# KAN basis by sigmoid instead of tanh, first gathers within the routing, and 16-bit one-hot tables with the pairs innermost

### Which function is being tuned?

```python
def _rswaf(x, grid):                       # grid: 8 points, INV_DENOM = 0.5
    t = jnp.tanh((x[..., None] - grid) * INV_DENOM)
    return 1.0 - t * t
def _L0_ffn_ref(hidden_states, gate_W, ...):
    probs = jax.nn.softmax(x @ gate_W, axis=-1)           # x: 2048 x 128
    rw, sel = jax.lax.top_k(probs, TOP_K)                 # 2 of 8 experts
    rw = rw / rw.sum(axis=-1, keepdims=True)
    ...
    h = gelu(jnp.einsum('th,ehf->etf', x, mlp_W1) + mlp_b1[:, None, :])       # F = 512
    mlp_out = jnp.einsum('etf,efh->eth', h, mlp_W2) + mlp_b2[:, None, :]
    h0 = _layernorm(x[None], kan_ln_g0[:, None, :], kan_ln_b0[:, None, :])
    basis0 = _rswaf(h0, grid).reshape(E2, T, H * G)
    z = jnp.einsum('eti,eio->eto', basis0, kan_sl_W0) + kan_sl_b0[:, None, :] # 256 wide
    h1 = _layernorm(z, kan_ln_g1[:, None, :], kan_ln_b1[:, None, :])
    basis1 = _rswaf(h1, grid).reshape(E2, T, F2 * G)
    kan_out = jnp.einsum('eti,eio->eto', basis1, kan_sl_W1) + kan_sl_b1[:, None, :]
    ...
x = x + 0.5 * _L0_ffn_ref(_layernorm(x, axis=-1), ...)
x = x + _L0_attn_ref(_layernorm(x, axis=-1), ...)
x = x + 0.5 * _L0_ffn_ref(_layernorm(x, axis=-1), ...)
```

### Which lines change?

Six things are done. The basis is `(s - 1) * s` of a sigmoid `s` (that is, `-(1 - tanh²)/4`), the factor `-4` is put in where z and y are taken, and the column sums go. `in_slot`, `in_row` and `numbers` have the 32 pairs of a token innermost, and all operands that make them are 16 bits wide. `rows_of` is made directly after the 32 matmuls, ahead of the expert tables and the weights, with fewer steps. GpSimd issues the first three gathers within `route`, and SyncE no longer waits at its end for the stores of `x_rows`. In the first layer the MLP weights are loaded first, and the attention weights within `moe_blocks`, one transfer after another. In `moe_blocks` the addition of the MLP's first bias, and the first KAN block's basis, stand elsewhere in VectorE's order, and ScalarE loads the sigmoid's table at the start of a layer and ahead of the KAN blocks.

```diff
@@ constants
-    k.pair_no = sb("pair_no", [P, TOPK * NT])
+    k.pair_no = sb("pair_no", [P, TOPK * NT], F16)
+    k.lane_of = sb("lane_of", [P, P, NT], F16)
@@ route
-        row_f = sb("row_f", [P, TOPK, NT])
-        slot_f = sb("slot_f", [P, TOPK, NT])
-        in_row = sb("in_row", [P, TOPK * NT, P], F16)
-        in_slot = sb("in_slot", [P, TOPK * NT, NS], F16)
-        numbers = sb("numbers", [P, TOPK * NT, 2, NS], F16)
+        row_f = sb("row_f", [P, TOPK, NT], F16)
+        slot_f = sb("slot_f", [P, TOPK, NT], F16)
+        in_row = sb("in_row", [P, P, TOPK * NT], F16)
+        in_slot = sb("in_slot", [P, NS, TOPK * NT], F16)
+        numbers = sb("numbers", [P, 2, NS, TOPK * NT], F16)
...
-                if n == 0:
-                    dve.wait_ge(k.kan_loaded[0], 16 * 2)
-                    by_rows = k.kan_w1[:, 0].rearrange("p c g o -> p (c g) o")
...
-                    dve.sem_inc(folded, 1)
...
-                nc.vector.tensor_tensor(in_slot[:], bc(slot_f[:].rearrange("p j t -> p (j t)"), 2, NS),
-                                        bc(k.lane_no[:, 0:NS], 1, TOPK * NT), ALU.is_equal).then_inc(in_slot_ready, 1)
+                for j in range(TOPK):
+                    last = nc.vector.tensor_tensor(in_slot[:, :, j * NT:(j + 1) * NT], bc(slot_f[:, j], 1, NS),
+                                                   k.lane_of[:, 0:NS], ALU.is_equal)
+                last.then_inc(in_slot_ready, 1)
                 dve.wait_ge(in_slot_ready, 1)
-                nc.vector.tensor_tensor(numbers[:, :, 0], in_slot[:], bc(k.pair_no[:], 2, NS),
+                nc.vector.tensor_tensor(numbers[:, 0], in_slot[:], bc(k.pair_no[:], 1, NS),
                                         ALU.mult).then_inc(numbers_ready, 1)
                 for j in range(TOPK):
-                    nc.vector.tensor_tensor(in_row[:, j * NT:(j + 1) * NT], bc(row_f[:, j], 2, P),
-                                            bc(k.lane_no[:], 1, NT), ALU.is_equal).then_inc(in_row_ready, 1)
+                    pairs = slice(j * NT, (j + 1) * NT)
+                    nc.vector.tensor_tensor(in_row[:, :, pairs], bc(row_f[:, j], 1, P), k.lane_of[:],
+                                            ALU.is_equal).then_inc(in_row_ready, 1)
...
+                mlp_blocks = dve.value_load(k.n_mlp[0:1, 0:1], min_val=0, max_val=MAXB)
...
+                dve.wait_ge(found_ready, 1)
+                link(nc.vector.tensor_copy(found[:], found_ps[:]))
...
+                link(nc.vector.tensor_tensor(k.rows_of[:, 0:NS, 0], token[:], kan_rows[:], ALU.add))
+                dve.sem_inc(rows_ready, 1)
+                nc.vector.tensor_copy(k.rows_first[:], k.rows_of[:, bass.ds(at_first, 3), 0:1]).then_inc(rows_ready, 1)
...
@@ route, SyncE
-                if n == 0:
-                    load_kan(sp, k, a, n, 0)
-                    load_kan(sp, k, a, n, 1)
-                else:
-                    load_mlps(sp, k, a, n)
-                    load_kan(sp, k, a, n, 0)
+                load_mlps(sp, k, a, n)
+                if n == 0:
                     load_shared(sp, k, a)
+                load_kan(sp, k, a, n, 0)
...
-                if n == 0:
-                    load_kan(sp, k, a, n, 3)
-                    load_mlps(sp, k, a, n)
-                    load_attention(sp, s, a)
-                else:
-                    load_kan(sp, k, a, n, 2)
-                    load_kan(sp, k, a, n, 3)
-                sp.wait_ge(k.rows_in_dram[n], 32)
+                load_kan(sp, k, a, n, 2)
+                load_kan(sp, k, a, n, 3)
@@ route, GpSimd (the same gathers go from the head of moe_blocks)
+                pool.wait_ge(k.rows_in_dram[n], 32)
+                pool.wait_ge(rows_ready, 1)
+                gather(k.m_x_in[0], k.rows_of[:, 1, 0:1], k.m_loaded[0])
+                pool.wait_ge(rows_ready, 2)
+                gather(k.k_x_in, k.rows_first[:, 0], k.k_loaded)
+                gather(k.m_x_in[1], k.rows_of[:, 2, 0:1], k.m_loaded[1])
@@ route, TensorE: column_sums(0) to column_sums(3) go
-                        last = nc.tensor.matmul(found_ps[:], in_row[:, v], numbers[:, v], start=(v == 0),
+                        last = nc.tensor.matmul(found_ps[:], in_row[:, :, v], numbers[:, :, :, v], start=(v == 0),
@@ moe_blocks, VectorE
-                    nc.vector.tensor_tensor(basis1[:, part], tanh1[:, part], tanh1[:, part],
-                                            ALU.mult).then_inc(basis1_ready, 1)
+                    nc.vector.scalar_tensor_tensor(basis1[:, part], sig1[:, part], 1.0, sig1[:, part], ALU.subtract,
+                                                   ALU.mult).then_inc(basis1_ready, 1)
...
-                    nc.vector.tensor_tensor(z[:], k.kan_b0[:, bass.ds(e, 1)], z_ps, ALU.subtract).then_inc(z_ready, 1)
+                    nc.vector.scalar_tensor_tensor(z[:], z_ps, -4.0, k.kan_b0[:, bass.ds(e, 1)].rearrange("p o f -> p (o f)"),
+                                                   ALU.mult, ALU.add).then_inc(z_ready, 1)
...
+                m_take_z(1, mlp_experts(dve, 1, 1)[0])
+                hills0(0, 0)
+                hills0(0, 1)
                 with dve.Fori(0, pairs) as ii:
                     e_pair = mlp_experts(dve, 2 * ii, 4)
                     for u in range(2):
                         i = 2 * ii + u
-                        dve.wait_ge(m_z_done, i + 1)
-                        nc.vector.tensor_tensor(m_z[:], m_z_ps[:], k.mlp_b1[:, bass.ds(e_pair[u + 1], 1)],
-                                                ALU.add).then_inc(m_z_ready, 1)
                         dve.wait_ge(m_turned, i + 2)
                         nc.vector.tensor_copy(m_xT[:], m_xT_ps[:, 0:P]).then_inc(m_xT_ready, 1)
                         m_take_y(i, u, e_pair[u])
+                        m_take_z(i + 2, e_pair[u + 2])
@@ moe_blocks, ScalarE
-                        ins = nc.scalar.activation(tanh1[:, g], h1T[:], ACT.Tanh, bias=float(-0.5 * GRID[g]),
-                                                   scale=0.5)
+                        ins = nc.scalar.activation(sig1[:, g], h1T[:], ACT.Sigmoid, bias=float(-GRID[g]))
...
-                act.preload_act_table(ACT.Gelu)
+                act.preload_act_table(ACT.Sigmoid)
...
+                act.preload_act_table(ACT.Sigmoid)
                 act.wait_ge(basis0_ready, H0)
@@ moe_blocks, SyncE
+                if out is None:
+                    sp.wait_ge(m_turned, 1)
+                    load_attention(sp, s, a)
```

More of the change, by code:

```diff
@@ L81, in constants @@
     k.part_i = sb("part_i", [P, 3], I32)
-    k.N_CONST = 12
+    k.N_CONST = 13
 def make_constants(pool, k):
@@ L135, in moe_weights @@
 def moe_weights(nc, k, ctx, n):
-    sb = lambda name, shape: ctx.enter_context(nc.sbuf_tensor(f"{name}_{n}", shape, F32))
+    sb = lambda name, shape, dt=F32: ctx.enter_context(nc.sbuf_tensor(f"{name}_{n}", shape, dt))
+    k.m_x_in = [sb(f"m_x_in{u}", [P, C]) for u in range(2)]
+    k.k_x_in = sb("k_x_in", [P, C])
+    k.rows_first = sb("k_rows_first", [P, 3, 1], I32)
+    k.m_loaded = [k.sem(f"m_loaded{u}_{n}") for u in range(2)]
+    k.k_loaded = k.sem(f"k_loaded_{n}")
     k.kan_w0 = sb("kan_w0", [P, E2, G, F2])
@@ L385, in _ @@
-                nc.vector.tensor_copy(k.n_mlp[:], blocks_up_to[:, E2 - 1:E2])
+                    pairs = slice(j * NT, (j + 1) * NT)
+                    nc.vector.tensor_tensor(in_row[:, :, pairs], bc(row_f[:, j], 1, P), k.lane_of[:],
+                                            ALU.is_equal).then_inc(in_row_ready, 1)
+                link(nc.vector.tensor_copy(k.n_mlp[:], blocks_up_to[:, E2 - 1:E2]))
+                nc.vector.tensor_scalar(kan_rows[:], k.slot_no[:], blocks_up_to[:, E2 - 1:E2], float(T),
+                                        ALU.is_ge, ALU.mult)
@@ new lines, in _ @@
+                mlp_blocks = dve.value_load(k.n_mlp[0:1, 0:1], min_val=0, max_val=MAXB)
+                at_first = nc.s_assert_within(mlp_blocks + 2, 0, NQ - 3, skip_runtime_bounds_check_because=BOUND)
+                dve.wait_ge(found_ready, 1)
+                link(nc.vector.tensor_copy(found[:], found_ps[:]))
+                nc.vector.scalar_tensor_tensor(spare[:], found[:, 1], 0.0, k.spare_row[:], ALU.is_equal, ALU.mult)
+                link(nc.vector.scalar_tensor_tensor(code[:], found[:, 0], float(P), found[:, 1], ALU.mult, ALU.add))
@@ new lines, in _ @@
+                link(nc.vector.tensor_scalar(code[:], code[:], -1.0, 0.0, ALU.add, ALU.max))
+                nc.vector.tensor_scalar(token[:], code[:], float(T), -float(T), ALU.is_ge, ALU.mult)
+                link(nc.vector.tensor_tensor(kan_rows[:], code[:], kan_rows[:], ALU.add))
+                link(nc.vector.tensor_tensor(k.rows_of[:, 0:NS, 0], token[:], kan_rows[:], ALU.add))
+                dve.sem_inc(rows_ready, 1)
+                nc.vector.tensor_copy(k.rows_first[:], k.rows_of[:, bass.ds(at_first, 3), 0:1]).then_inc(rows_ready, 1)
@@ L386, in _ @@
```

(123 more changed lines are left out.)

69 lines of the change are left out of this document (18 added, 51 removed).

### What did one profiled run look like?

How to read it: one execution, slowest core, us unless ns; L and a number is a source line. 1 busy time by engine, 2 the same in 40 slices (tenths; PEclk the granted TensorE clock), 3 DMA queues, 4 the chain that set the end, 5 groups by cost and what they waited for, 6 DMA issues and landing times. The chain is left out here.

```text
span 742.9 us, 18487 instructions
## 1 busy us (share of the span) xinstructions
PE 588.7 (79%) x6151; PEld 482.2 (65%) x6152; DVE 467.4 (63%) x1183; ACT 269.6 (36%) x762; POOL 249.4 (34%) x315
## 2 busy tenths in 40 slices
PE   5684998999999718777799949952599799999970
PEld 5572666988888714556588835652366588888860
DVE  6851445878877669699233374558244477778854
ACT  2202223545544403810455612240232255445520
POOL 4003775333433425630000020120477634333420
PEclk9997999999999978876799988955799999999996
DMA  9993111000000040000000000079311100000005
GB/s 305 355 266 102 53 49 34 14 14 14 20 16 14 14 121 2 4 2 12 12 5 4 4 0 1 1 265 361 152 53 49 35 12 18 18 14 14 18 15 173
DMA packets 40816, 48.96 MB, mean 66 GB/s; under 512 B 7232, under 2 KB 33184, under 8 KB 39232
## 3 DMA queue, kind: packets, MB, share of 16 engines
q1 hardware_dynamic: 31616, 36.08, 15.2%
q0 software_dynamic: 4928, 10.10, 4.8%
q10 hardware_dynamic: 4224, 2.10, 0.9%
HBM read 38.05 MB, written 10.22 MB: 65 GB/s over the span
## 5 line engine op out<-in xcount | busy, mean ns | idle before, releaser
L1010 ACT ACTIVATE k_tanh<-k_h1T 128x256 f32<-128x256 f32 x264 | 84.4, 402 | 143.2 <-DVE k_h1T L907 143.2
L810 PEld LDWEIGHTS k_y_ps<-kan_w,k_basis 128*128 128x128 f32 x1056 | 122.9, 192 | 7.2 <-issue 5.6
L810 PE MATMUL k_y_ps<-kan_w,k_basis 128*128 x1056 | 123.4, 275 | 5.1 <-DVE k_basis L883 5.1
L800 PE MATMUL k_z_ps<-kan_w,k_basis 128*128 x528 | 124.6, 390 | 0.0
L800 PEld LDWEIGHTS k_z_ps<-kan_w,k_basis 128*128 128x128 f32 x528 | 99.4, 193 | 15.9 <-issue 0.8
L883 DVE TENSOR_TENSOR k_basis<-k_tanh 128x512 f32<-128x512 f32 x132 | 85.7, 691 | 10.8 <-ACT k_tanh L1010 10.7
L671 POOL DMA_INDIRECT y_rows<-k_y,k_rows_out x33 | 42.3, 1282 | 100.8 <-DVE k_y L914 98.1
L1002 ACT ACTIVATE k_tanh<-k_h0T 128x128 f32<-128x128 f32 x264 | 55.9, 294 | 17.7 <-DVE k_h0T L871 17.6
L933 DVE TENSOR_TENSOR m_z<-m_z_ps,mlp_b 128x512 f32<-128x512 f32 x38 | 26.3, 692 | 40.9 <-PE m_z_ps L779 40.0
L1483 DVE TENSOR_REDUCE p_minus_max<-p_ps 128x6 f32<-128x960 f32 (+1 forms) x44 | 46.2, 1120 | 6.5 <-PE p_ps L1400 5.1
L1519 ACT ACTIVATE got<-p_ps 128x960 f32<-128x960 f32 (+1 forms) x44 | 39.3, 944 | 27.6 <-PE p_ps L1435 27.6
(11 more groups left out here) (236 smaller groups left out, 981.7 us busy)
## 6 DMA issues: line engine op xcount, KB each, us to landing
kan_w<-in_L_ffn_kan_sl_W_dram SPq DMA_DIRECT2D x16, 1024.0 KB, 11.0
x_rows<-got SPq DMA_DIRECT2D x4, 1024.0 KB, 11.9
mlp_w<-in_L_ffn_mlp_W_dram SPq DMA_DIRECT2D x2, 1024.0 KB, 7.8
mlp_w<-in_L_ffn_mlp_W_dram SPq DMA_DIRECT2D x8, 256.0 KB, 7.0
mlp_b<-in_L_ffn_mlp_b_dram SPq DMA_DIRECT2D x2, 1024.0 KB, 7.8
got<-y_rows SPq DMA_DIRECT2D x8, 256.0 KB, 4.8
got<-y_rows ACTq DMA_DIRECT2D x8, 256.0 KB, 5.1
xs<-in_L_attn_x_dram SPq DMA_DIRECT2D x4, 256.0 KB, 3.6
```

The costliest lines, as they stand in the source:

```text
L800: last = nc.tensor.matmul(z_ps, basis0[:, g], k.kan_w0[:, bass.ds(e, 1), g], start=(g == 0), stop=(g == G - 1))
L810: last = nc.tensor.matmul(y_ps, basis1[:, g, c], k.kan_w1[:, bass.ds(e, 1), c, g], start=(g == 0 and c == 0), stop=(g == G - 1 and c == F2 ...
L1010: ins = nc.scalar.activation(tanh1[:, g], h1T[:], ACT.Tanh, bias=float(-0.5 * GRID[g]), scale=0.5)
```

### How fast was the old version?

| | before |
|---|---|
| median of 3 runs | 749.8 us |
| profiled execution: time, span | 744.77 us, 742.9 us |
| busy: PE, DVE, ACT, POOL | 588.7, 467.4, 269.6, 249.4 us |
| granted TensorE clock, mean | 0.903 |
| DMA: packets, bytes | 40816, 48.96 MB |

### What did the forecast say?

The prediction took the kernel as bound by a chain ending with each routing's first gather, later by the MLP and KAN round. Its terms, 17.5 + 4.5 + 1.5 - 2.5 = 21 us, gave 728.5 us, between 719 and 739.

### Did it help?

The kernel now needs 2.5% less time.

| | before | after |
|---|---|---|
| median | 748.27 us (4 runs, 746.11 to 750.38) | 727.38 us (4 runs, 723.78 to 732.84) |
| ratio, 95% interval | | 0.9745 (0.9699 to 0.9791) |
| profiled execution: time, span | 744.77, 742.9 us | 732.84, 731.0 us |
| busy: PE, DVE, ACT, POOL | 588.7, 467.4, 269.6, 249.4 us | 577.0, 455.7, 274.2, 251.5 us |
| granted TensorE clock, mean | 0.903 | 0.900 |

The account below looks back on a forecast made before the run.

Parts of the forecast that it names:

- the first gathered rows: First routing: gather issued at 39 us, landing 8.7 us later at about 47.5, 17.5 us earlier than before.
- the first step that failed: First routing: column sums hold TensorE and the engines' meeting until 54.8 us; without them, gather follows known rows and their store.
- The second routing: Layer 2's routing: 4.5 us gained, not 7, since the store of the rows lands only near 517 us.
- The tables that the term rested on: Second routing: two tables of 4.49 us together and two 1.69 us operations take half with 16-bit operands, saving 3.9 us.
- The operations of the KAN round: KAN blocks: the three-operand basis stays near 691 ns, and a sigmoid costs ScalarE what a tanh does.
- the strongest way to slower: KAN round: three-operand form costs 0.2 us more at 512 columns; 198 uses cost 40 us, giving 769 us.
- the two small terms: Both layers: extra table loads cost perhaps 2.5 us in all; VectorE's new order in the MLP blocks gives about 1.5.
- the table loads: ScalarE, each layer: two more loads of 1.28 us each, perhaps 2.5 us in all where waited for.
- the new order: MLP blocks: the new order of VectorE gives about 1.5 us.

### Why the total was right and some of its steps were not

The prediction was 728.5 us, and 727.4 us was measured. Its sum was 21 us, and the medians differ by 20.9. That they meet so closely is partly luck: the interval of the ratio leaves anything from 15.6 to 22.5 us, and the steps below missed in both directions.

The main cause of the gain is that TensorE begins the first layer's MLP blocks at 48.25 us instead of 66.12, 17.9 us earlier. The prediction had 17.5 us for the first gathered rows, which came 18.9 us earlier. It let the gather go at 39 us and land in 8.7 us, as before; the gather went at 40.5 us, with the rows known at 39.4, and landed in 5.75. These two misses nearly cancel. Why the landing was shorter was not tried by itself.

How those 17.5 us come about is the first step that failed. The prediction said that the column sums of the KAN weights hold the meeting of the engines, and that without them the gather can go once the rows are known and stored. With the sums gone alone (the kernel before, with the sigmoid basis) the rows were known at 42 us, yet the gather went at 50.5 and the first product came at 60.6 us, 5.5 us earlier than before; the kernel took 744.2 us, 0.9941 of the time before (0.9899 to 0.9983). Behind the sums stood the next wait: all engines meet at the end of the routing, and SyncE gets there only when it has issued every load, the attention weights last, at 49.2 us. The other parts of the change take that wait away, or see to it that the rows and the weights are there by then. Put back singly into the changed kernel, they moved the first product by 4.3 us (MLP weights behind the KAN weights: the product waits for its weights), 3.6 us (attention weights in the routing: 735.3 us, ratio 0.9868, 0.9800 to 0.9935), 2.7 us (the first gathers at the head of the blocks) and 0.7 us (the tables); apart from the two times and their ratios, all of this is read from traces. With the 5.5 us of the sums that is 16.8 of the 17.9; the shares need not add up, since several waits end near each other. That the rows of each block are worked out directly behind the 32 matmuls was not put back: they were known 1.45 us behind the last of these instead of 4.3.

The second routing is the term that was mis-sized: 4.5 us predicted, 1.45 measured up to the first product. The prediction let the gather go as soon as the store of the rows lands, and left that landing where it was. In kind that held: the gather waited for the store. But the store was issued 1.4 us later in the routing and landed 32.1 us into it, where before it had landed at 30.6, and the gather went another 0.8 us later, so that it gained 2.3 us. From there to the first product it took 7.3 us instead of 6.4, in part because TensorE now transposes the first KAN block's rows ahead of that product. Why the store was issued later was not tried.

The tables that the term rested on did fall by half (in_row from 4.49 to 2.35 us, all of them by 3.6 us). The Trainium skill, "VectorE: DVE Perf Modes", section "The perf-mode tier table (the rule you actually need)", gives `tensor_tensor` on bf16 operands in SBUF twice the rate of fp32 ones; the trace agrees for float16, with 1218 ns for 2048 elements against 2284. But with the pairs innermost both operands of the 32 matmuls are read with a step of 32 elements, and each took 175 ns instead of 88 at the same granted clock of 0.50. They ended 4.6 us behind the last table instead of 1.5, which gave back 3.2 of the 3.6 us. With the tables as before, the second layer's gather went at the same time and its first product came only 0.8 us later. With in_row alone as before a matmul still took 162 ns, so the moving operand's step alone makes most of the price. The Trainium skill, "Advanced Engine Details and Errata", section "SBUF Cachelines", says that reads want at least two hits on a line of 16 bytes, and that another line at each access costs; a step of 64 bytes is such a read, and the 162 ns agree with it, though no run here varied the step.

The operations of the KAN round cost what was predicted. The three-operand form takes 690 ns where the plain one took 691, and a sigmoid takes 402 and 294 ns as the tanh did; the strongest way to slower, 0.2 us more for each three-operand form, did not happen. The round itself took 1.56 us more in the first layer and 0.29 in the second; kernels with the same blocks took 131.1 to 133.3 us in the first, so the 1.56 us can't be told from scatter.

Of the two small terms the table loads were put too high. Four more are there, 1.28 us each, and 2.5 us were put down for them. The kernel with the sums gone alone has these loads and the old order of VectorE: from the first MLP product to the first z of a KAN block it took 0.86 us more than before in the first layer and 0.78 in the second, about 1.6 us in all. The changed kernel took 0.59 more and 0.33 less, which leaves about 1.4 us for the new order, near the 1.5 predicted; both figures come from single traces. In the changed kernel ScalarE had to wait for TensorE anyway: the first load of the gelu's table began at 50.44 us and took 1.28, and the transposes that its operation needs came only at 52.03.

The two profiles alone would have misled: they differ by 11.9 us, since this execution of the changed kernel ran the last block's matmuls at a granted clock of 0.70 and 0.55, 4.4 us in all.

### What carries over to other kernels?

Where engines meet at the end of a stage, find every one's last instruction, the queue engine's issuing too: taking away the last one is worth only the distance to the next (here 5.5 us of the 17.9), and work that needs no meeting should be issued ahead of it. Load first what the next stage needs first. When a table is turned round to make its writer faster, price its reader in the new order; here TensorE gave back 3.2 of VectorE's 3.6 us.

### What did the runs show of the hardware?

A matmul of 128 x 92 in 16 bits took 87 to 88 ns with neighbouring elements (52 ns in the first routing of the kernel before, where TensorE had been busy with column sums until just ahead of them) and 162 to 176 ns with a step of 64 bytes in the moving operand, whether or not the weight load had that step too. The 176 ns were the same where the granted clock stood at 1.00 and at 0.50. One issue of a 1 MB load by SyncE took up to 11.07 us (15.66 to 26.73 us in the changed kernel) with the DMA engines at a share of 0.96, and held everything behind it on SyncE, the store of the rows too. The last block's 32 matmuls of a layer, after the same 2.56 us of idle TensorE, ran at a granted clock of 1.00 in some executions (3.83 us) and of 0.55 to 0.70 in others (5.37 to 6.75 us); what decides it was not tried.
